# Eight matmuls into an unread PSUM bank are taken out ahead of the first LayerNorm broadcast

### What does this kernel compute?

```python
g = einsum('bsd,de->bse', x, Wg) + bg        # x: 8 x 4096 x 1024
v = einsum('bsd,de->bse', x, Wv) + bv
d = einsum('bsd,de->bse', x, Wd) + bd
x_scan = sigmoid(g) * tanh(v)
a = 0.001 + 0.998 * sigmoid(d)
x = layernorm(x + linear_scan(x_scan, a))    # h_t = a_t h_{t-1} + x_t
xr = mu_r * x + (1 - mu_r) * x_prev          # x_prev: x one step back
xk = mu_k * x + (1 - mu_k) * x_prev
out = sigmoid(xr @ W_r.T) * (square(relu(xk @ W_k.T)) @ W_v.T)
x = layernorm(x + out)
```

### Which lines change?

The loop of eight matmuls between the first trio and the first broadcast of each tile is gone. The twenty matmuls ahead of the second broadcast stay.

```diff
@@ -600,9 +600,6 @@
                 stats(i, 1, lambda: W(t, "ten", s_pcp, i))
                 if has2:
                     trio(i + 2, 0)
-                for _ in range(8):
-                    t.matmul(out=pkk[0:1, 0:N], lhsT=ones_col[:, :],
-                             rhs=xbf[:, 0:N], start=True, stop=True)
                 bcast(q1)
                 if has2:
                     for ke in range(1, 6):
```

### What does the profiler show before the change?

One profiled execution on the slowest core, in us unless ns is written; L12 is line 12 of the kernel. 1 busy time (PEld: TensorE's weight loads), 2 busy tenths in 40 slices (PEclk: granted clock), 3 DMA queues, 4 the chain that ended last, 5 costly groups with the idle time before them and its releaser, 6 DMA issues.

```text
span 1113.0 us, 22075 instructions; the slowest of 8 cores (1098.9 to 1113.0 us)
## 1 busy us (share of the span) xinstructions
PE 875.9 (79%) x6976; PEld 684.2 (61%) x6976; DVE 651.9 (59%) x1039; ACT 554.0 (50%) x1182; POOL 499.7 (45%) x784
## 2 busy tenths in 40 slices
PE   1460568999888989898899889888999898956564
PEld 1350447576767677676767676767767676735353
DVE  1334245574848484666667575848485756656544
ACT  2120335656465655556565656465555656543332
POOL 3668634445444445435344544344445444331201
PEclk9786879898999999899989998999989998988878
DMA  6659231121021212121212111021212120200002
GB/s 189 213 189 299 95 113 39 39 66 50 5 74 39 77 39 77 39 77 39 77 39 71 45 34 57 27 77 40 77 39 78 39 77 1 77 1 21 18 1 75
DMA packets 46814, 75.87 MB, mean 68 GB/s; under 512 B 3184, under 2 KB 36976, under 8 KB 46704
## 3 DMA queue, kind: packets, MB, share of 16 engines
q0 software_dynamic: 11712, 39.85, 11.1%
q1 hardware_dynamic: 18096, 17.85, 5.5%
q10 hardware_dynamic: 16896, 16.78, 4.5%
HBM read 57.69 MB, written 16.78 MB: 67 GB/s over the span
## 4 chain that ended last, share of the span: by engine, by line
PE 38%; DVE 27%; ACT 17%; issue 8%; DMA 5%; POOL 3%; DVEq 1%; ACTq 0%; POOLq 0%; SPq 0%
PE po L636 9%; DVE xrk L534 6%; PE pkr L616 5%; ACT rk L402 4%; PE pkk L616 4%; PE psb L580 4%; ACT kab L405 4%; PE pg L568 4%; PE pv L568 4%; PE pd L568 3%; DVE z L519 3%; DVE rbuf L530 3%; DVE y L523 3%; DVE z L458 2%; PE psb L587 2%
## 5 line engine op out<-in xcount | busy, mean ns | idle before, releaser
L568 PE MATMUL pg<-xbf,wbwg 128*128 128x256 bf16 x1024 | 142.5, 285 | 118.7 <-ACT sg L355 62.7
L290 POOL TENSOR_TENSOR z<-z,xnew 128x256 f32<-128x256 f32 x120 | 118.0, 991 | 191.9 <-DVE carry L463 190.6
L568 PEld LDWEIGHTS pg<-xbf,wbwg 128*128 128x128 bf16 x1024 | 99.4, 101 | 160.0 <-issue 145.6
L239 POOL TENSOR_TENSOR xs<-sg,tv 128x256 f32<-128x256 f32 x128 | 101.8, 796 | 205.3 <-ACT sd L361 198.7
L568 PE MATMUL pv<-xbf,wbwv 128*128 128x256 bf16 x1024 | 144.2, 288 | 0.0
L568 PE MATMUL pd<-xbf,wbwd 128*128 128x256 bf16 x1024 | 139.7, 282 | 0.0
L458 DVE TENSOR_TENSOR_SCAN z<-aa,carry,xs 128x256 f32<-128x256 f32 x128 | 123.0, 961 | 22.1 <-DVE carry L463 8.9
L636 PE MATMUL po<-kab,wbwvf 128*128 128x256 bf16 x1024 | 114.4, 272 | 21.5 <-ACT kab L405 21.5
L355 ACT ACTIVATE sg<-pg,bpk_s 128x256 f32<-128x256 f32 x128 | 60.5, 473 | 136.4 <-PE pg L568 70.3
L548 DVE TENSOR_TENSOR z<-rbuf,po 128x256 f32<-128x256 f32 x128 | 54.0, 422 | 123.9 <-PE po L636 123.9
L636 PEld LDWEIGHTS po<-kab,wbwvf 128*128 128x128 bf16 x1024 | 96.2, 98 | 39.7 <-issue 25.5
(11 more groups left out here) (141 smaller groups left out, 1573.3 us busy)
## 6 DMA issues: line engine op xcount, KB each, us to landing
xnew<-xT SPq DMA_DIRECT2D x32, 512.0 KB, 4.9
yT<-y ACTq DMA_DIRECT2D x32, 512.0 KB, 4.1
stage<-xT POOLq DMA_DIRECT2D x28, 512.0 KB, 4.8
stage<-wg POOLq DMA_DIRECT2D x6, 256.0 KB, 4.0
stage<-wv POOLq DMA_DIRECT2D x6, 256.0 KB, 4.1
xrk<-wd POOLq DMA_DIRECT2D x6, 256.0 KB, 4.4
xrk<-wg POOLq DMA_DIRECT2D x6, 256.0 KB, 4.3
kab<-wv POOLq DMA_DIRECT2D x6, 256.0 KB, 4.9
```

Of the source, the lines that this page charges most:

```text
L239: INC(g.tensor_tensor(out=blk(xs, ke), in0=half(sg, ke % 2), in1=half(tv, ke % 2), op=ALU.mult), "pool", s_attnv, 1)
L290: INC(g.tensor_tensor(out=blk(Z(i + 1), ke), in0=blk(Z(i + 1), ke), in1=blk(xnew, ke), op=ALU.add), "pool", s_z, 1)
L568: ins = t.matmul(out=bank[:, 0:N], lhsT=wtile(w, ke, kd), rhs=xbf_blk(ti, kd), start=(kd == 0), stop=(kd == NB - 1))
```

### What were the times without the change?

| | |
|---|---|
| time, median of 5 | 1114.51 us (1110.44 to 1117.93) |
| profiled execution, its time / span | 1114.51 us / 1113.0 us |
| spans of the 8 cores | 1098.9 to 1113.0 us |
| mean granted TensorE clock, by core | 0.917 to 0.929 |
| busy PE / PE weight load | 875.9 us (79%) / 684.2 us (61%) |
| busy DVE / ACT / POOL | 651.9 (59%) / 554.0 (50%) / 499.7 us (45%) |
| the eight matmuls (L604), all 16 tiles | 128 matmuls, 16.9 us busy |

### What was predicted before the run?

The prediction took the chain from TensorE sums through `row_inv` and broadcast to VectorE's passes as the bound where the change acts; 7.0 us gained less 4 us for clock left 3 us: about 1111 us, range 1104 to 1121.

### Faster or slower?

The kernel needs nearly the same time, 0.48% less.

The kernel without the block took 1110.77 us (median of 24 runs), beside 1116.38 us for the kernel before in the runs on the same chips. The ratio is 0.9952, with a 95% interval of 0.9939 to 0.9966: 5.4 us, or 0.5%, faster. The ratio leaves out the executions in the chip's slower state (one die at a lower granted clock and over 1% longer), so it gives 5.4 us and not the 5.6 between the medians.

What follows compares the result with a forecast made beforehand.

Steps and rivals of the forecast that it cites:

- the start of the broadcast is on the path: First normalisation of a tile: the earlier broadcast is mostly kept, since ScalarE's sigmoids waited 13 times for VectorE's `xrk`, not TensorE.
- direct gain: First broadcast of a tile starts earlier: 5 x 0.44 + 5 x 0.96 = 7.0 us; nothing in 6 of 16 stages.
- the clock gives some back: Trio behind the first broadcast: more lower-clock spells, charged 0.4 us for each of ten stages, 4 us.
- the hole as its origin: TensorE idle at the first broadcast, 0.47 us in one stage, precedes a lower-clock trio; without the block every stage has it.
- The mis-sized term: Lower-clock spells behind the first broadcast: 0.4 us charged for each of ten stages, 4 us given back.
- The rival that spells lie on the path: Spells behind the broadcast cost 1.8 us each in ten stages: 18 us, less 7 gained, 1126 us; chance of slower 0.20.

### Why was the prediction right?

**The main cause.** The eight matmuls, which nobody read, stood between the end of the inverse deviation and the broadcast that VectorE waits for. Taking them out let the broadcast start 0.49 us earlier on average over tiles 1 to 13 of all cores (7.97 to 7.48 us behind the start of the sums), and the chain behind it runs through VectorE, so that this shortens the tile (59.72 to 59.40 us). Part of it is given back by a lower TensorE clock behind the broadcast. Net, 1116.38 us became 1110.77, ratio 0.9952.

**That the start of the broadcast is on the path** was right. With the eight matmuls kept but moved behind the broadcast the kernel was the fastest of all, 1106.38 us, ratio 0.9899. So TensorE work that was saved is not the reason. There the broadcast started 0.62 us earlier than in the kernel before, the trio behind it no earlier (9.35 us behind the start of the sums, beside 9.36), and the tile was 0.65 us shorter. With sixteen matmuls instead of eight the kernel was slower (1.0065), the broadcast 0.58 us later and the tile 0.55 us longer. With the block gone and the inverse deviation made one 0.5 us ScalarE instruction later instead, the gain was gone (ratio 1.0012, interval 0.9993 to 1.0032).

**The size of the direct gain.** I had summed 0.44 us for stages (tiles) at full clock, 0.96 us for those where the trio ahead of the broadcast (products of tile i+2 for one feature block) ran slow, and nothing for those that already waited, 7.0 us. The traces give 13 x 0.49 = 6.4 us for the thirteen tiles. By kind of tile, in all cores: where the sums and the trio ahead ran at full clock the start moved from 7.26 us (53 tiles) to 6.87 (58 tiles), and with a slow trio ahead from 9.36 (27 tiles) to 8.37 (36 tiles).

**That the clock gives some back** was right, and so was the hole as its origin. I call it a spell where the trios within 7 us behind the broadcast together take over 0.8 us more than at full clock. Spells went from 18 to 50 of 104 tiles. With four matmuls ahead of the broadcast there were 15, with the block behind it 5, and with the block gone and `row_inv` later still 66. Before the spell of a tile of core 2, at 568 us, TensorE had idled 0.46 us ahead of the broadcast and 0.69 us behind it, with only the broadcast's own matmuls between. The granted clock was 0.53 in the slow stretch and 1.00 on both sides of it, and eight matmuls took 1.91 us there beside 1.04. The Trainium skill, page "TensorE: Matmul & The Clock Gate", Part 1, says that the default state is throttled, that activity lifts the throttle, and its table names two states, 1.2 and 2.4 GHz. The trace agrees with these two levels.

**The mis-sized term** is how much is given back. I had said that without the block every stage has such a hole, and charged ten stages with 0.4 us, 4 us. Not every stage has it: where the trio ahead ran slow (36 of 104 tiles) the broadcast follows it without waiting, and none of these 36 had a spell. There were 32 more spells in 104 tiles, 4.0 in a core, at about 0.5 us: 2.0 us. So 6.4 - 2.0 = 4.4 us stay by the two counts, 13 x 0.32 = 4.2 us by the periods, and 5.4 us by the measured times, where I had said 3. The counts come from one profiled execution and leave out tiles 0, 14 and 15; what makes the last 1.0 to 1.2 us stays open. The rival that spells lie on the path at 1.8 us each, which would have made the kernel slower, has the length of the spell right (1.7 us) but not its price.

The direction and both mechanisms were as forecast. That the forecast time of 1111 us was met to 0.2 us is luck in part: it was counted from 1114.51 us, and the kernel before took 1116.38 us in the runs beside the result. The gain is 0.48%, its interval 0.34 to 0.61%, so on which side of half a per cent it lies is not settled.

The two terms reproduce every kernel to 0.03 us a tile. A change of the period is the change of the broadcast's start plus 0.5 us x the change of spells / 104:

| against the kernel before | start, us | spells | sum of the two | period, measured |
|---|---|---|---|---|
| block gone | -0.49 | +32 | -0.34 | -0.32 |
| block behind the broadcast | -0.62 | -13 | -0.68 | -0.65 |
| four matmuls | -0.49 | -3 | -0.50 | -0.48 |
| sixteen matmuls | +0.58 | -12 | +0.52 | +0.55 |
| block gone, `row_inv` later | 0.00 | +48 | +0.23 | +0.20 |

The first and the last row fix the price of a spell, at 0.6 and 0.4 us; the 0.5 us is between them. In the other three the spells hardly count (0.06 us or less), and they test the start of the broadcast.

The mean start holds one more effect of the clock. A slow trio ahead of the broadcast makes it 1.5 us late with the block gone (8.37 beside 6.87), and there were 36 such tiles, beside 27 before and 25 with the block behind the broadcast. That the missing block makes these too is likely by the counts, but no run separates it.

**Why a spell costs so little, and where.** A spell makes the trios behind the broadcast about 1.7 us longer in sum, but TensorE has slack there: the first FFN product starts only 0.7 us later, and ScalarE's first sigmoid on it still waits for VectorE's `xrk` (1.5 us instead of 1.8). What the spell reaches is GpSimd. A tile with a spell in the kernel after, from the timeline of its core 2 (start us, us, engine, line, what, idle before and its releaser):

```profile
575.84 0.72 POOL L239 TENSOR_TENSOR xs<-sg,tv 128x256 f32<-128x256 f32 x1 [3.51 <-ACT sd L361]
...
577.29 2.28 DVE L530 TENSOR_TENSOR rbuf<-y 128x2048 f32<-128x2048 f32 x1
577.39 3.63 POOL L290 TENSOR_TENSOR z<-z,xnew 128x256 f32<-128x256 f32 x2
...
579.67 5.22 DVE L534 SCALAR_TENSOR_TENSOR xrk<-rbuf,bpk_s,y 128x256 bf16<-128x256 f32 x8
```

And one without a spell in the kernel with the eight matmuls behind the broadcast (timeline, core 5):

```profile
634.97 0.73 POOL L239 TENSOR_TENSOR xs<-sg,tv 128x256 f32<-128x256 f32 x1 [1.77 <-ACT sd L361]
...
636.27 0.72 POOL L290 TENSOR_TENSOR z<-z,xnew 128x256 f32<-128x256 f32 x1
...
637.78 2.28 DVE L530 TENSOR_TENSOR rbuf<-y 128x2048 f32<-128x2048 f32 x1
638.01 2.64 POOL L290 TENSOR_TENSOR z<-z,xnew 128x256 f32<-128x256 f32 x1 [1.01 <-DVE carry L463]
...
640.16 4.75 DVE L534 SCALAR_TENSOR_TENSOR xrk<-rbuf,bpk_s,y 128x256 bf16<-128x256 f32 x8
```

The product `xs` comes late where the trio was slow (GpSimd idles 3.51 us for it instead of 1.77), and so do the additions of `z` that stand behind it in GpSimd's order. One of them ran before VectorE's pass L530 without the spell; with it both fall into L530 and the eight passes L534. Those passes, which stand ahead of the `xrk` that the sigmoids wait for, then take 5.22 us instead of 4.75. This is so in every tile: in all six kernels two additions fall into L530 and L534 in each tile with a spell, and one in each without. Within the kernel after, in tiles with fast sums and trio ahead, L534 starts 11.13 us behind the broadcast with a spell (44 tiles) and 10.96 without (14 tiles), and from its start to that of the next instruction it takes 0.30 us more (4.98 instead of 4.67). That is 0.17 + 0.30 = 0.47 us, close to the price of a spell. This is read from the traces; no run moved the additions by themselves.

The Trainium skill, page "SBUF — State Buffer", section "SBUF: two separate sides", says that VectorE and GpSimd lock one pair of ports against each other for a whole instruction, where VectorE's has two SBUF inputs and GpSimd's reads SBUF. The trace agrees: an addition that takes 0.72 us alone took 2.64 us when it started 0.23 us into L530 (both inputs of L530 lie in SBUF), and ended 0.59 us behind it.

### What carries over to other kernels?

Here matmuls that only keep the clock up cost nothing where they ended before the wait that they stood in: with four of them ahead of the broadcast it started at 6.85 us in the tiles at full clock, beside 6.87 without any. Where the trio ahead ran slow and nothing was waited for, the same four cost 0.5 us (8.90 beside 8.37). Look, tile by tile, at whether the instruction behind such matmuls still waits for anything. Where it does not wait, try moving them behind it, into the next hole, before taking them out: here removal gained 0.5%, moving them 1.0%. And price a spell of low clock by what it delays on the path (0.5 us here), not by how much longer the matmuls become (1.7 us).

### What did the runs show of the hardware that I had not expected?

Holes of 0.46 us (0.8 us in seven tiles) and 0.69 us in TensorE's work, 1.1 us apart, came before a fall of the clock to its lower level in most tiles of the kernel without the block: 44 of the 58 whose sums (under 2.0 us) and trio ahead had run at full clock had a spell. In the other 14 the first trio behind the broadcast started as late, and no spell came; why is open. Filling either hole was enough. With four matmuls of one output row (0.43 us) in the first hole, the second was left: of 65 such tiles the 62 with the first hole filled had no spell, and the 3 in which 0.29 us of it remained had one each. With eight behind the broadcast the first hole was left, and it was 0 of 68. In the kernel before, with no hole ahead of the broadcast, it was 0 of 53.

TensorE's clock thus reached VectorE's time by way of GpSimd: the eight passes L534 took 4.98 us instead of 4.67 though nothing in them had changed.
